# Maxima split, transposed and copied within one step; the queries' groups moved by a step

## The edit

The maxima's transposes and copy move from one step behind GpSimd's split into its own step (`LAG_M` 5 to 4) and to another place in it: TensorE does them after the fourth scores, ahead of the down product, and ScalarE copies behind the fourth exponential. GpSimd splits at the front of its step. From the third batch on, the queries' groups start 1, 2 and 5 steps after `LAG_QT` in place of 0, 2 and 4; the store to `q_scratch` follows one step behind the third group.

```diff
-LAG_M = 5
+LAG_M = 4
...
-                    if b >= len(DELAYS) and s == LAG_QT + KV * b + 2 * group:
+                    if b >= len(DELAYS) and s == LAG_QT + KV * b + (1, 2, 5)[group]:
...
             i = q_group(s)
             if i is not None:
-                return [("q", i), None]
+                q = ("q", i)
+            else:
+                q = None
             i = half_batch(s, LAG_M)
             if i is not None:
-                return [("m", i), None]
+                return [q, ("m", i)]
+            if q is not None:
+                return [q, None]
...
             for s in range(FIRST, LAST):
+                b = half_batch(s, LAG_NEG)
+                if b is not None:
+                    negmax = nm[:, b // 2 % 2, :, b % 2 * HH:b % 2 * HH + HH]
+                    pool.wait_ge(max_done, 4 * 4 * (b + 1))
+                    pool.wait_ge(m_transposed, b)
+                    gp.tensor_copy(ns[:, :, 0, :], negmax).then_inc(n_one, 1)
...
                 v = stage(s, LAG_FFN + 1)
...
-                b = half_batch(s, LAG_NEG)
-                if b is not None:
...
                 exps(s, 3)
+                m_copy = half_batch(s, LAG_M) is not None and uses[0] is None
+                if m_copy:
+                    extra(uses[1])
...
-                extra(uses[1])
+                if not m_copy:
+                    extra(uses[1])
...
+                m_first = half_batch(s, LAG_M) is not None and uses[0] is None
+                if m_first:
+                    extra(uses[1])
                 if values_last(s) and not in_q(s):
                     values(s)
                 v = stage(s, LAG_DOWN)
...
-                extra(uses[1])
+                if not m_first:
+                    extra(uses[1])
```

More of the change, by code:

```diff
@@ L436, in _ @@
             for s in range(FIRST, LAST):
+                b = half_batch(s, LAG_NEG)
[4 more added lines that the diff above has]
+                    gp.tensor_copy(ns[:, :, 0, :], negmax).then_inc(n_one, 1)
+                    pool.wait_ge(n_one, b + 1)
+                    gp.tensor_tensor(nres[:, :, :], negmax, ns[:, :, 0, :], ALU.subtract).then_inc(n_res, 1)
+                    pool.wait_ge(n_res, b + 1)
+                    gp.tensor_copy(ns[:, :, 1, :], nres[:, :, :]).then_inc(n_two, 1)
+                    pool.wait_ge(n_two, b + 1)
+                    gp.tensor_tensor(ns[:, :, 2, :], nres[:, :, :], ns[:, :, 1, :], ALU.subtract).then_inc(n_three, 1)
                 v = stage(s, LAG_FFN + 1)
```

## The computation

```python
def xattn(q, k, v):                       # 32 query heads, 8 key heads, D = 16
    qh = q.reshape(B, S, KV, G, D).transpose(0, 2, 3, 1, 4)
    kh = k.reshape(B, S, KV, D).transpose(0, 2, 1, 3)
    vh = v.reshape(B, S, KV, D).transpose(0, 2, 1, 3)
    scores = jnp.einsum('bkgsd,bktd->bkgst', qh, kh) / math.sqrt(D)
    weights = jax.nn.softmax(scores, axis=-1)
    return jnp.einsum('bkgst,bktd->bkgsd', weights, vh)...
def ffn(x, w_gate, w_up, w_down):         # _mx_linear: both operands to block floating point
    gate, up = _mx_linear(x, w_gate), _mx_linear(x, w_up)
    return _mx_linear(jax.nn.silu(gate) * up, w_down)
# x: (8, 256, 512) f32, ctx: (8, 256, 128) f32
x = x + xattn(_layernorm(x), ctx, ctx)
x = x + ffn(_layernorm(x), w_gate, w_up, w_down)
```

## Baseline

| | |
|---|---|
| profiled execution | 589.26 us, span 587.5 us |
| VectorE (DVE) busy | 513.5 us (87%) |
| TensorE (PE) busy | 471.5 us (80%) |
| ScalarE (ACT) busy | 364.1 us (62%) |
| GpSimd (POOL) busy | 341.4 us (58%) |
| store to q_scratch | 8 DMAs of 960 KB, median 5.0 us from issue to landing |
| loads of qT from q_scratch | 96 DMAs of 128 KB, median 7.1 us |

### Profiler output for the unedited kernel

One profiled execution on the slowest core, in us unless ns is written; L12 is line 12 of the kernel. 1 busy time (PEld: TensorE's weight loads), 2 busy tenths in 40 slices (PEclk: granted clock), 3 DMA queues, 4 the chain that ended last, 5 costly groups with the idle time before them and its releaser, 6 DMA issues. The chain is left out here.

```text
span 587.5 us, 10675 instructions
## 1 busy us (share of the span) xinstructions
PE 471.5 (80%) x3360; PEld 239.7 (41%) x3360; DVE 513.5 (87%) x1001; ACT 364.1 (62%) x667; POOL 341.4 (58%) x396
## 2 busy tenths in 40 slices
PE   0525555776788999999999989989999998986785
PEld 0213332333344454545455445545454553432331
DVE  5997998999886989989998989999999998687874
ACT  7545355667775776776686658666666657743431
POOL 5786665655542547655655555564655557567664
PEclk9999999787898999999999989999999999997987
DMA  6397696399019503920690287029304100000001
GB/s 228 138 181 191 174 158 133 112 180 136 3 45 158 50 1 101 145 43 19 126 125 20 80 94 61 20 70 126 48 2 64 14 19 2 20 19 1 20 18 37
DMA packets 62263, 46.70 MB, mean 79 GB/s; under 512 B 4096, under 2 KB 52992, under 8 KB 62208
## 3 DMA queue, kind: packets, MB, share of 16 engines
q1 hardware_dynamic: 54800, 32.52, 36.7%
q10 hardware_dynamic: 7408, 13.50, 7.8%
HBM read 33.55 MB, written 12.06 MB: 78 GB/s over the span
## 5 line engine op out<-in xcount | busy, mean ns | idle before, releaser
L686 DVE TENSOR_REDUCE nm<-scores 128x2 f32<-128x512 f32 x256 | 172.8, 683 | 22.3 <-PE scores L865 21.0
L530 ACT ACTIVATE pt<-scores 128x512 f32<-128x512 f32 x256 | 151.5, 596 | 52.5 <-PE scores L884 50.7
L441 POOL TENSOR_TENSOR ffn<-ffn,u_inv 128x512 fp8e4<-128x512 f32 x64 | 67.2, 1049 | 99.8 <-DVE u_inv L672 99.4
L865 PE MATMUL scores<-kT,qT 96*128 96x256 bf16 x512 | 105.6, 294 | 14.0 <-ACT pt L530 10.6
L884 PE MATMUL scores<-qT,kT 99*128 99x512 bf16 x256 | 100.7, 397 | 13.4 <-DMA qT<-mT 5.9
L484 POOL TENSOR_TENSOR ffn<-ffn,u_exp 128x512 bf16<-128x512 fp8e4 x64 | 67.3, 1051 | 29.6 <-DVE ffn L754 29.6
L865 PEld LDWEIGHTS scores<-kT,qT 96*128 96x128 bf16 x512 | 50.8, 105 | 61.3 <-ACT pt L530 20.6
L450 POOL TENSOR_TENSOR ffn<-ffn,wscale 128x1024 bf16<-128x1024 bf16 x24 | 45.7, 1902 | 50.1 <-DVE ffn L746 50.0
L1020 PE MATMUL wabs<-wT,ffn 128*128 128x512 bf16 x256 | 68.7, 392 | 1.4 <-ACT ffn L605 1.4
L969 PE MATMUL gate_ps<-wT,ffn 128*128 128x512 bf16 x256 | 67.3, 385 | 1.5 <-DVE ffn L799 1.5
L996 PE MATMUL up_ps<-wT,ffn 128*128 128x512 bf16 x256 | 67.6, 387 | 0.0
(11 more groups left out here) (85 smaller groups left out, 778.7 us busy)
## 6 DMA issues: line engine op xcount, KB each, us to landing
qT<-q_scratch SPq DMA_DIRECT2D x96, 128.0 KB, 7.1
q_scratch<-qTs SPq DMA_DIRECT2D x8, 960.0 KB, 5.0
xr<-in_x SPq DMA_DIRECT2D x8, 512.0 KB, 8.0
out<-xr SPq DMA_DIRECT2D x16, 256.0 KB, 2.1
xr<-in_L_ffn_w_gate ACTq DMA_DIRECT2D x6, 512.0 KB, 4.3
kT<-q_scratch SPq DMA_DIRECT2D x48, 64.0 KB, 10.1
xr<-in_L_ffn_w_up ACTq DMA_DIRECT2D x5, 512.0 KB, 9.5
xr<-in_L_ffn_w_down ACTq DMA_DIRECT2D x5, 512.0 KB, 4.0
```

The source lines that it names most:

```text
L441: gp.tensor_tensor(blocks(u8), blocks(u[v % 2]), spread(u_inv[:, :]), ALU.mult, saturate=False).then_inc(u8_done, 1)
L530: sc.activation(pt[g % 2][:, tc, hp * 512:hp * 512 + 512], s_bank["exp", 4 * g + n][:, :], ACT.Exp, scale=float(D) ** -0.5).then_inc(exp_d ...
L686: ve.tensor_reduce(nm[:, b % 2, c, h:h + 2], scores, AX.X, ALU.max, negate=True).then_inc(max_done, 1)
L865: last = te.matmul(s_bank["max", 4 * g + n][:, j * S:j * S + S], qT[b % 2][0:KROWS, G * kv + 2 * hp + j, c * P:c * P + P], kT[b % 3][0:KRO ...
```

## Forecast, written ahead of the run

The prediction took VectorE to bound the kernel, busy for 513.5 of 587.5 us, so only its idle time could be won. Its sum was 591.0 - 10 - 3 + 4 + 1 = 583 us, with 575 to 590 as the range.

## Timing with the edit

New time over old: 1.0147, so slower.

The kernel became slower: 599.56 us (597.69 to 601.29) against 590.93 us, a ratio of 1.0147 (95% interval 1.0108 to 1.0185). The profiled execution's span is 597.2 us. VectorE is busy for 511.0 of them where it was 513.5 of 587.5, so its idle time, span less busy, went from 74.0 to 86.2 us.

A forecast was written before the change was run, and what follows sets the result against it.

The forecast's parts named there:

- The step that failed: SyncE's queue: the queries' store right ahead of the high half's loads, some 2 us late in four batches, costing about 4 us.
- The strongest way to the other side: High half's loads 3 to 4 us late in all six batches, none hidden by VectorE: 20 us lost against 13 won, 598 us.
- What the change wins: VectorE's idle time: about 10 us from its waits for scores and about 3 from those for the second layernorm.
- VectorE's wait for scores: VectorE's largest wait, for the scores whose maxima it takes: about 10 of 21.0 us to go, since its buffers hide part.
- the wait for the second layernorm: VectorE waiting for ScalarE's second layernorm: queries' groups leave its steps, returning about 3 of the 9.3 us.
- The waits for the maxima's rows: TensorE and its weight loads idle 11.5 and 5.9 us for the rows' transfer to qT; those 17.4 us go.
- GpSimd's split at the front: GpSimd's split ahead of the FFN's quantisation delays it some 0.3 us a time, mostly hidden: 1 us.

## Review

### Why the prediction was wrong

- **The main cause.** The kernel became 8.6 us slower because the 960 KB store of the transposed queries, a step later than before, is issued directly ahead of the six loads of the high half, which the scores need about nine microseconds on. Five times TensorE starts those scores 3.2 to 3.6 us late (16.7 us together), and VectorE, which bounds the kernel, stops with it: 2.9, 2.8, 3.0, 2.6 and 3.2 us, 14.5 us together. Behind three of the five stops TensorE's clock fell as well. With only the order of these issues swapped, loads first, the changed kernel took 579.1 us in place of 599.6. With only that store moved late in the kernel before, it took 606.7 us against 590.8.

- **The step that failed** is the size of this term. The prediction had the mechanism, with the right lines and the right order in the queue, but it put the loads 2 us late in four batches, which makes 8 us, and charged about 4 without saying where the other half goes. Measured by the swap, the store's place cost 20.4 us. Four things were undersized. The wait was 3.2 to 3.6 us long. It came five times, since one of the two batches ahead of the first output had it as well (at 179 us the loads are issued right behind the store there too). And VectorE hid hardly anything: of 3.58 us late scores it idled 2.98, since it works the scores off as they come and holds no stock that covers three microseconds. The fourth is the clock. Behind three of the five stops TensorE's mean granted clock was 0.59 to 0.61 for about 4 us (four products near 307 us took 1.79 us in place of 1.03), and behind the other two it stayed at 1.00. Against the kernel with the loads first, the batches with a stop took 3.5 and 3.2 us more where the clock stayed and 5.3 and 5.1 us more where it fell. By these four batches a fall cost some 1.9 us, and three of them some 5 to 6 of the 20.4 us: an estimate. VectorE's waits agree. The five direct waits are 14.5 of the 19.3 us of waits for scores that the swap returned; another 3.9 are nine short waits that follow the three stops at which the clock fell, and none follows the other two.

- **The strongest way to the other side** in the prediction, 598 us if the high loads came 3 to 4 us late in all six batches and none of it was hidden, is what happened, in five batches. Its price of 20 us is close to the 20.4 measured, partly by luck, since it had one wait more and no fall of the clock. The mistake was to treat it as a tail. The issue times and the landing times of the trace before could have sized it: the last load was issued near 290.4 us and its scores ran at 296.8, 6.5 us later, while these loads took a median of 5.4 and up to 8.8 us to land. There was little room for a transfer of 5.0 us ahead of them. The Trainium skill ("DMA: Bandwidth & Descriptors", Queues, rings and completion order) says that one issuing engine's DMAs use one row of rings and that each DMA engine takes descriptors in ring order. The traces agree: these loads' median time to land went from 5.4 to 6.9 us with the store ahead and came back to 5.6 with the store behind. The issue of the six took longer as well, in one batch 5.35 us in place of 2.89, and 3.09 with the store behind. How the lateness divides between the longer issue and the later landing was not measured.

- **What the change wins came out near the forecast, in part by luck.** The prediction had about 10 us of VectorE's wait for scores and 3 us of its wait for the second layernorm coming back, less 1 us for GpSimd: 12 us. With the store out of the way the kernel was 11.7 us faster than before. The parts differ: the wait for scores fell from 21.0 to 13.4 us, 7.6 in place of 10; the wait for the second layernorm only from 9.3 to 8.5, and in the changed kernel it rose to 10.8, so that term missed; 3.6 us are VectorE's busy time, which fell from 513.5 to 509.9, with no cause shown and no term in the sum.

- **The waits for the maxima's rows** went away entirely, as forecast, but the prediction read them too large. It gave TensorE 11.5 us and the weight loads 5.9; the lines have it the other way round, 5.9 us in 4 waits for the matmuls and 11.5 in 7 for their weight loads. Each of the four matmul waits stands at the same time as one of the seven, so 7 half batches of 16 were late and not 11, and the 17.4 us count the same stops twice. With the groups of queries put back, all these waits are gone and VectorE's wait for scores still falls by only 1.5 us, from 21.0 to 19.5, beside a new wait of 12.4 us of the maxima's transposes. So removing the waits for the rows did not by itself bring back the 10 us charged to them; most of the 7.6 us came only with the groups moved.

- **Split of the gain by run.** With the groups of queries put back the changed kernel took 585.7 us: the maxima's part alone is worth 5.0 us. The moved groups add 6.6 us when the loads come first. The likely reason is that the maxima's transposes then need not wait for a group to be read from the bank they share (12.4 us with the groups back); it was not tested alone.

- **GpSimd's split at the front** was charged 1 us. Put back to the middle of the step, with the early transposes kept, the kernel took 629.0 us: TensorE waited 33.5 us for the split. So the early transposes need the split at the front. The 1 us itself was not measured.

### What to carry to other kernels

When work moves by a step, follow the DMA issues that move with it and read what then stands ahead of a load with a near deadline in the same queue: last issue, time to land, and first use give the room, and if the room is smaller than what is put ahead, count the whole lateness at every occurrence. Here a wait of some 3 us in the feeding engine cost the bounding one nearly its full length (14.5 of 16.7 us), and some 2 us more wherever TensorE's clock fell behind it. When waits are added up, count a matmul and its weight load once. Before a good change is dropped for a slow result, swap the order of the issues: here that turned 1.5% slower into 1.9% faster.

### What was not expected of the hardware

A stop of TensorE is not always followed by a lower clock. Behind three of the changed kernel's five stops (3.27, 3.58 and 3.27 us) the mean granted clock was 0.59 to 0.61 over about 4 us, and behind two as long (3.43 and 3.16 us) it was 1.00. With the late store alone in the kernel before, it fell behind all four stops of 3.2 to 3.9 us (0.57 to 0.65 over 4 us). So a late load is paid twice in some batches and once in others. Yet a lower clock early on cost nothing that shows: the fastest execution with the loads first, 576.8 us, had the lowest mean clock of its four, 0.934 against 0.966 and 0.967, with 0.62 in the stretch from 50 to 100 us, where TensorE is busy for 27.9 of 50 us and VectorE for 48.1.
